# Attention on one latent value tile for all heads, with a value product for each pair of heads, and the first exponentials inside the last projection

## The edit

The values of the heads are no longer computed ahead. The latents are brought back to rows (`latents_back`: four products of 64 columns a group, one copy a group) into `cK`, one tile of 65 columns for each key tile, and the attention of every head multiplies with it. The value weights are applied to the attended latents instead: in periods 15 to 27, 29 and 31 one product of 512 columns (`value_pair`) takes the transposed output of two heads through block-diagonal weights `wv_b`, VectorE copies it back into `woL`; the sixteenth pair comes in the third stage. The queries are projected at key tiles 3 and 7 of a period instead of 4 and 9. The last group's projection is cut into halves, with the scores of the first three groups of three between them; the first four groups share one PSUM buffer (`buf`), while the other buffer's banks still serve the first stage. ScalarE normalises two tiles more than before, VectorE two fewer. The third projection changes places with the transposes beside it.

The diff, cut to its core (semaphore names, addresses and unchanged neighbours are left out):

```diff
+NG0 = 4
+PAIR_AT = tuple(range(NH - 1, NH + 12)) + (2 * NH - 3, 2 * NH - 1)
...
-ACT_NORM = (6, 10, 14)
+ACT_NORM = (6, 7, 10, 11, 14)
+X_USES = [("R", 0), ("M", 0), ("M", 1), ("R", 1), ("C", 0), ("R", 2), ("C", 1)]
 X_AT = {use: k for k, use in enumerate(X_USES)}
+N_X = len(X_USES)
...
+        wv_b = kmem.take("wv_b", [128, NH * 64])
+        b1 = kmem.at
         cT = kmem.take("cT", [128, SEQ])
-        Vsb = [kmem.take(f"V{rt}", [128, 1040]) for rt in range(RT_F)]
+        cK = kmem.take("cK", [128, RT_F * 65])
+        kmem.take("spare", [128, 14500])
...
+        def buf(e):
+            return 0 if e < NG0 else (e + 1) % NS
...
-            for rt in range(RT_F):
-                pl.memset(Vsb[rt][:, :].rearrange("p (h c) -> p h c", c=65)[:, :, 64:65],
-                          1.0).then_inc(p_V1, 1)
+            pl.memset(cK3[:, :, 64:65], 1.0).then_inc(p_V1, 1)
+            pl.memset(wv_b[:, :], 0.0).then_inc(p_V1, 1)
+            pl.wait_ge(p_V1, 2)
             pl.memset(ones_b[:, :], 1.0).then_inc(p_row, 1)
             pl.memset(brow_b[:, :], 0.0).then_inc(p_row, 1)
...
             pl.wait_ge(t_PB, RT_F // GR)
+            for ph in range(2):
+                pl.dma_start(
+                    out=wv_b[ph * 64:(ph + 1) * 64, :].rearrange("p (a c) -> p a c", c=128)[
+                        :, :, ph * 64:(ph + 1) * 64],
+                    in_=wkvbv_d.rearrange("p (a b c) -> p b a c", b=2, c=64)[:, ph, :, :]).then_inc(d_wv, 16)
             pl.dma_start(out=wo_b[:, :].rearrange("p (t c) -> p t c", c=D),
                          in_=wo_d.rearrange("(t p) c -> p t c", p=128)).then_inc(d_wo, 16)
...
+            def squares(g, ps):
                 if g == 0:
                     te.wait_ge(p_blk, 3)
                 te.wait_ge(a_sq, g + 1)
-                wait_x(k)
-                te.matmul(psX[k % 2][:, :], blk_f[:, :], sq[:, :], start=True,
-                          stop=True).then_inc(t_X, 1)
-            def values(rt):
-                if rt == 0:
-                    te.wait_ge(d_wkvbv, 16)
-                te.wait_ge(v_ct, rt // GR + 1)
-                for half in range(2):
-                    k = X_AT["V", rt, half]
-                    wait_x(k)
-                    te.matmul(psX[k % 2][:, :], cT[0:64, rt * 128:(rt + 1) * 128],
-                              wkvbv_b[:, half * 512:(half + 1) * 512], start=True,
-                              stop=True).then_inc(t_X, 1)
+                te.matmul(ps[:, :], blk_f[:, :], sq[:, :], start=True, stop=True).then_inc(t_X, 1)
+            def latents_back(g, ps):
+                te.wait_ge(v_ct, g + 1)
+                for j in range(GR):
+                    rt = g * GR + j
+                    mm = te.matmul(ps[:, j * 64:(j + 1) * 64], cT[0:64, rt * 128:(rt + 1) * 128],
+                                   ident_b[0:64, 0:64], start=True, stop=True)
...
-            def first_query(h):
-                te.matmul(psP[h][:, 0:512], wqbaug_b[:, h * 192:h * 192 + 128], rqT[:, 0:512],
+            def first_query(h, ps_a, ps_b):
+                te.matmul(ps_a, wqbaug_b[:, h * 192:h * 192 + 128], rqT[:, 0:512],
                           start=True, stop=True).then_inc(t_Qa, 1)
-                te.matmul(psP[h][:, 512:1024], wqbaug_b[:, h * 192 + 128:h * 192 + 256], rqT[:, 0:512],
+                te.matmul(ps_b, wqbaug_b[:, h * 192 + 128:h * 192 + 256], rqT[:, 0:512],
                           start=True, stop=True).then_inc(t_Qb, 1)
...
             te.wait_ge(d_ident, 16)
             for rt in range(RT_F):
                 g = rt // GR - 1
-                if g >= 0 and rt % GR == 0:
+                if g == 2 and rt % GR == 0:
+                    transposes(rt)
                     project_a(g)
-                transposes(rt)
-                if g >= 0 and rt % GR == 0:
+                elif g >= 0 and rt % GR == 0:
+                    project_a(g)
+                    transposes(rt)
                     project_b(g)
+                else:
+                    transposes(rt)
                 if g >= 0 and rt % GR == 1:
-                    squares(g)
+                    wait_x(X_AT["R", g])
+                    squares(g, psX[X_AT["R", g] % 2])
                 if rt == GR + 3:
                     merge_qk(0)
                     merge_qk(1)
-                if rt >= 2 * GR:
-                    values(rt - 2 * GR)
-            values(RT_F - 2 * GR)
-            values(RT_F - 2 * GR + 1)
+                if g >= 1 and rt % GR == 2:
+                    wait_x(X_AT["C", g - 1])
+                    latents_back(g - 1, psX[X_AT["C", g - 1] % 2])
+                if g == 2 and rt % GR == 2:
+                    project_b(g)
             te.wait_ge(a_slab, 2 * RT_F)
-            te.wait_ge(x_X, X_AT["M", 1] + 1)
+            te.wait_ge(x_X, N_X)
             te.wait_ge(v_wq, 1)
             te.wait_ge(p_one, 3)
-            first_query(0)
-            first_query(1)
-            project_a(RT_F // GR - 1)
-            values(RT_F - 2 * GR + 2)
-            project_b(RT_F // GR - 1)
-            values(RT_F - 2 * GR + 3)
+            first_query(0, psP[0][:, 0:512], psP[0][:, 512:1024])
+            latents_back(2, psX[1])
+            first_query(1, psP[1][:, 512:1024], psX[0][:, :])
...
+                if i == 2:
+                    mm._wait_ge(v_cK, 2)
                 if i >= 3:
                     mm._wait_ge(v_ob, i - 2)
                 mm.then_inc(t_Qa, 1)
+            def value_pair(pi, ps, queries):
+                c, p = divmod(pi, NH // 2)
+                if pi == 0:
+                    te.wait_ge(d_wv, 32)
+                te.wait_ge(d_ob[pi % NOB], 16 * (pi // NOB + 1))
+                te.wait_ge(v_qx, queries)
+                if pi == NH - 2:
+                    te.wait_ge(v_ob, 2 * NH - 1)
+                te.matmul(ps, wv_b[:, p * 128:(p + 1) * 128], woL[p][:, c * 512:(c + 1) * 512],
+                          start=True, stop=True).then_inc(t_V, 1)
             def query_b(i):
                 c, h = divmod(i, NH)
...
-                    mm = te.matmul(psS[e % NS][:, j * 512:(j + 1) * 512],
+                    mm = te.matmul(psS[buf(e)][:, j * 512:(j + 1) * 512],
                                    cT[:, kt * 128:(kt + 1) * 128], QX[i % 3][:, :],
                                    start=True, stop=True)
-                    if j == 0 and e >= NS:
+                    if j == 0 and 1 <= e < NG0:
+                        mm._wait_ge(a_exp, e)
+                    elif j == 0 and e > NG0:
                         mm._wait_ge(a_exp, e - NS + 1)
                 mm.then_inc(t_S, 1)
...
+                            te.wait_ge(v_qx, 2)
+                            te.wait_ge(x_X, N_X)
+                            te.wait_ge(v_cK, 1)
+                            te.wait_ge(p_V1, 1)
                         elif i + 1 < 2 * NH:
                             te.wait_ge(v_qx, i + 2)
+                            if i - 1 in PAIR_AT:
+                                te.wait_ge(v_V, PAIR_AT.index(i - 1) + 1)
                         else:
                             te.wait_ge(v_ob, i - 1)
+                    if i == 0 and kt == 3 * GR:
+                        te.wait_ge(v_cK, 2)
                     for t in range(4):
                         mm = te.matmul(psO[i % 2][:, t * 65:(t + 1) * 65],
                                        eS[e % NE][:, j * 512 + t * 128:j * 512 + (t + 1) * 128],
-                                       Vsb[kt][:, h * 65:(h + 1) * 65], start=(kt == 0 and t == 0),
+                                       cK[:, kt * 65:(kt + 1) * 65], start=(kt == 0 and t == 0),
                                        stop=(kt == RT_F - 1), skip_group_check=True)
                     if kt == RT_F - 1:
                         mm.then_inc(t_O, 1)
-                    if kt == 4 and i + 2 < 2 * NH:
+                    if kt == (3 if i >= 1 else 6) and i + 2 < 2 * NH:
                         query_a(i + 2)
-                    if kt == 9 and i + 2 < 2 * NH:
+                    if kt == (7 if i >= 1 else 11) and i + 2 < 2 * NH:
                         query_b(i + 2)
-            te.wait_ge(v_qx, 2)
+                    if kt == 11 and i in PAIR_AT:
+                        value_pair(PAIR_AT.index(i), psO[(i + 1) % 2][:, :], min(i + 3, 2 * NH))
+            project_a(3, range(0, RT_F // 2))
             scores(0)
-            squares(RT_F // GR - 1)
+            project_a(3, range(RT_F // 2, RT_F))
+            scores(1)
+            te.wait_ge(v_cK, 1)
+            squares(3, psX[1])
+            project_b(3, range(0, RT_F // 2))
+            scores(2)
+            project_b(3, range(RT_F // 2, RT_F))
+            te.wait_ge(x_X, N_X + 1)
+            latents_back(3, psX[1])
             te.wait_ge(p_row, 2)
             te.wait_ge(d_rows, 16)
-            te.wait_ge(p_V1, RT_F)
+            attend(0)
+            scores(3)
+            attend(1)
+            te.wait_ge(v_qx, 2)
+            te.wait_ge(v_kp, RT_F // GR)
```

(180 more changed lines are left out.)

3 lines of the change are left out of this document (removed).

## What the kernel has to compute

```python
x = x + _layernorm(_L0_attn_ref(_layernorm(x), ...))
x = x + _layernorm(_L0_ffn_ref(_layernorm(x), ...))      # dense 2048x2048 plus gated LoRA
# in _L0_attn_ref: 16 heads, latents of 64, q and k of 64 + 64 (rope), v of 64
ckv = hidden_states @ wkv_a
compressed_kv, k_pe = ckv[..., :64], ckv[..., 64:]
kv = rms_norm(compressed_kv, kv_a_norm_w) @ wkv_b         # per head: 64 of k_nope, 64 of v
attn = softmax(q @ k^T * 128**-0.5)
out = attn @ v                                            # per head, 64 columns
return out.transpose(0, 2, 1, 3).reshape(b, s, 16 * 64) @ wo
```

## The kernel as it stood

| | before |
|---|---|
| time, median of 3 runs | 592.46 us (591.67 to 593.69) |
| profiled execution: its own time | 590.92 us |
| its span, slowest of 8 cores | 589.4 us (581.0 to 589.4) |
| TensorE matmul busy | 485.5 us (82%) |
| ScalarE busy | 331.1 us (56%) |
| VectorE busy | 318.0 us (54%) |
| chain that ended last, by engine | ACT 42%, PE 41%, DMA 6%, DVE 6% |

### One profiled run, no edit

How to read it: one execution, slowest core, us unless ns; L and a number is a source line. 1 busy time by engine, 2 the same in 40 slices (tenths; PEclk the granted TensorE clock), 3 DMA queues, 4 the chain that set the end, 5 groups by cost and what they waited for, 6 DMA issues and landing times.

```text
span 589.4 us, 10335 instructions; the slowest of 8 cores (581.0 to 589.4 us)
## 1 busy us (share of the span) xinstructions
PE 485.5 (82%) x4032; PEld 258.0 (44%) x4032; DVE 318.0 (54%) x574; ACT 331.1 (56%) x362; POOL 23.9 (4%) x58
## 2 busy tenths in 40 slices
PE   0345859597999999999999998948999999999974
PEld 0222534232555555555555555423444444444431
DVE  3738983254444444444444442483768557676643
ACT  1326574836999999999999999110202102112022
POOL 3230000015000000000000000000000000000000
PEclk9999687777999999999999999979999999999988
DMA  8997710009999980000000004521323341123111
GB/s 254 253 248 264 222 64 1 1 1 143 166 180 180 171 142 10 11 11 10 11 10 11 11 10 152 187 73 37 118 61 144 96 118 73 36 79 100 38 71 71
DMA packets 35168, 56.57 MB, mean 96 GB/s; under 512 B 26800, under 2 KB 26800, under 8 KB 31024
## 3 DMA queue, kind: packets, MB, share of 16 engines
q1 hardware_dynamic: 30688, 39.86, 22.3%
q0 software_dynamic: 4432, 16.06, 16.4%
HBM read 57.29 MB, written 8.39 MB: 111 GB/s over the span
## 4 chain that ended last, share of the span: by engine, by line
ACT 42%; PE 41%; DMA 6%; DVE 6%; issue 3%; DVEq 0%; SPq 0%; ACTq 0%
ACT eS L790 38%; PE psF L636 18%; PE psW L613 8%; DMA xtmp<-x_full 6%; PE psA L443 3%; PE psP L429 2%; PE psX L478 2%; PE psB L450 2%; DVE st L868 1%; PE psF L649 1%; PE psF L646 1%; ACT slab L708 1%; PE psW L627 1%; ACT lnb L719 1%; PE psS L552 1%
## 5 line engine op out<-in xcount | busy, mean ns | idle before, releaser
L790 ACT ACTIVATE eS<-psS 128x1536 bf16<-128x1536 f32 x171 | 230.5, 1517 | 6.2 <-PE psS L552 6.1
L552 PE MATMUL psS<-QX,cT 128*128 128x512 bf16 x512 | 141.8, 386 | 15.0 <-ACT eS L790 14.8
L636 PE MATMUL psF<-Wt,lnT 128*128 128x512 bf16 x512 | 118.0, 386 | 3.8 <-DVE xr L1082 3.8
L575 PEld LDWEIGHTS psO<-V,eS 128*128 128x128 bf16 x2048 | 88.8, 98 | 45.5 <-issue 1.6
L575 PE MATMUL psO<-V,eS 128*128 128x65 bf16 x2048 | 96.4, 193 | 0.8 <-ACT eS L790 0.8
L636 PEld LDWEIGHTS psF<-Wt,lnT 128*128 128x128 bf16 x512 | 50.5, 99 | 65.1 <-issue 8.0
L429 PE MATMUL psP<-ident_b,lnb 128*128 128x128 bf16 x256 | 24.3, 271 | 46.3 <-DVE lnb L883 34.2
L552 PEld LDWEIGHTS psS<-QX,cT 128*128 128x128 bf16 x512 | 37.8, 98 | 54.8 <-ACT eS L790 28.9
L613 PE MATMUL psW<-wo_b,woL 128*128 128x512 bf16 x224 | 49.5, 379 | 4.0 <-ACT a_sb L820 3.9
L868 DVE BATCH_NORM_STATS2 st<-xtmp 128x6 f32<-128x512 f32 x64 | 39.5, 679 | 21.1 <-DMA xtmp<-x_full 21.1
L927 DVE CAST QX<-psO 64x512 bf16<-64x512 f32 x30 | 20.5, 683 | 55.2 <-PE psO L535 55.2
(11 more groups left out here) (111 smaller groups left out, 400.0 us busy)
## 6 DMA issues: line engine op xcount, KB each, us to landing
xtmp<-x_full SPq DMA_DIRECT2D x16, 1024.0 KB, 11.7
Wt<-wt POOLq DMA_DIRECT2D x16, 512.0 KB, 52.9
xr<-x_full SPq DMA_DIRECT2D x8, 1024.0 KB, 6.1
out<-xr SPq DMA_DIRECT2D x7, 1024.0 KB, 3.9
wo_b<-wo POOLq DMA_DIRECT2D x1, 4096.0 KB, 31.0
wqkva_b<-wqkva POOLq DMA_DIRECT2D x1, 1024.0 KB, 15.6
out<-xr SPq DMA_DIRECT2D x4, 256.0 KB, 2.2
agw_b<-agw POOLq DMA_DIRECT2D x1, 544.0 KB, 74.8
```

Source lines behind the costliest of these rows:

```text
L552: mm = te.matmul(psS[e % NS][:, j * 512:(j + 1) * 512], cT[:, kt * 128:(kt + 1) * 128], QX[i % 3][:, :], start=True, stop=True)
L575: mm = te.matmul(psO[i % 2][:, t * 65:(t + 1) * 65], eS[e % NE][:, j * 512 + t * 128:j * 512 + (t + 1) * 128], Vsb[kt][:, h * 65:(h + 1) * ...
L636: te.matmul(psF[:, c * 512:(c + 1) * 512], lnT2[q % 2][:, t * 128:(t + 1) * 128], Wt_sb[t][:, c * 512:(c + 1) * 512], start=(t == 0), stop ...
L790: ac.activation(eS[e % NE][:, 0:n], psS[e % NS][:, 0:n], AF.Exp, scale=SCALE).then_inc(a_exp, 1)._wait_ge(t_S, e + 1)
```

## Expected

ScalarE was taken to bound the attention, so an earlier steady flow sets the gain: 7 plus 10 us, together 17, less 1 us in the flow and about 0.7 us in the third stage, giving 577 us, range 568 to 587 us.

## Timing with the edit

Run time went down by 3.3%.

The changed kernel takes 572.88 us, median of 4 runs (572.3 to 574.05), beside 592.07 us of the kernel before: a ratio of 0.967 (95% interval 0.965 to 0.970), 19.2 us less. The profiled execution has a span of 570.8 us (589.4 before); its cores lie between 568.3 and 570.8 us (581.0 to 589.4 before).

A forecast was written before the change was run, and what follows sets the result against it.

The forecast's parts named there:

- ScalarE sets the pace of the attention: From 160 us to the attention's end: ScalarE busy 90.00 of 90 us, 68 exponentials, 1.32 us each; earlier steady flow counts.
- The transposes, and with them the first queries, come 7 us earlier: First stage: without value products and ScalarE copies, less two added normalisations, the transposes end 7 us earlier.
- The seventh exponential comes 19 us after the first queries, not 29.2: Start of attention: no last-group values between scores, first exponentials beside the halved last projection; another 10 us gained.
- The closer queries and the pairs cost 1 us: Attention periods: a 0.4 us pair product still fits on TensorE, but little room remains for VectorE; 1 us in all.
- the mechanism that the prediction named for the other side: Chained free-buffer waits stall TensorE half a microsecond or more in 28 periods; with smaller start gain 596 us; slower: 0.05.
- The last pair costs 0.7 us in the third stage: Third stage: the last pair's product and copy stand there and add about 0.7 us.
- 17 less 1.7 us: Whole kernel: 7 and 10 us gained before the steady flow, together 17, less 1 us in attention and about 0.7 behind.
- the gain at the start: Before the steady flow of exponentials: 7 us from earlier transposes and 10 us behind the first queries, together 17 us.
- the loss in the flow: In the attention: closer queries and pair products leave VectorE little room, put at 1 us in all.

## Review

### Why the prediction was right, and which of its terms were not

The prediction was 577 us, faster; measured were 572.88 us, ratio 0.967 (0.965 to 0.970). **The main cause is that the value products and their copies left the first stage.** With sixteen of these products and copies put back alone the kernel took 588.3 us, 15.4 of the 19.2 us that the change gives, although the new order of the first stage stayed as it was; the values left out in the old order were not run.

- *ScalarE sets the pace of the attention, so an earlier steady flow is what counts.* Right. Before, the last 165 exponentials ran without a break in 221.84 us, 1.345 us each (the prediction's 1.32 also counts those cut off at the ends of its window). The seventh started 28.0 us earlier after the change (148.56 to 120.54 us).
- *The transposes, and with them the first queries, come 7 us earlier: the part of the value work that stood on the chain, less two normalisations more on ScalarE.* The direction was right, the term too small: 17.4 us on the slowest cores (first queries at 101.98 instead of 119.38 us), 14.8 by the medians of the eight. The estimate was made from the busy time of these products and copies, and that does not give their cost. The products alone put back cost 2.6 us, the copies alone 4.1 us, both 15.4 us. In program order each value product waits for the copy of the product two before it, and each copy stands on ScalarE ahead of normalisations, slab copies, squares and inverse roots that TensorE waits for, so the two queues hold each other up. But waiting is the smaller part: of the 9.2 us by which both together delay the first queries beyond their sum, 2.7 us are longer waits, and 6.5 us are longer busy time of TensorE, which needs 43.54 us for the products that it does in 37.22 us with the products alone, at a granted clock of 0.72, not 0.83. That the clock fell because of the waits fits their order in time and was not shown by a run of its own. The prediction had no term for the clock.
- *The seventh exponential comes 19 us after the first queries, not 29.2.* Right: 18.6 us. But the early exponentials are only half of it: with all scores behind the whole last projection the kernel took 577.9 us, 5.0 more. The other half I put down to the values of the last group, which before stood between the scores; no run put them back, so that part is argued and not shown.
- *The closer queries and the pairs cost 1 us, since a product of 0.4 us fits into a period.* Wrong by a factor of seven: 7.0 us. The busy time fits, TensorE has 79.83 of 90 us busy after the change; the waits do not. With all pair products and their copies left out the 165 exponentials took 224.72 us instead of 228.87, and with the query products at their old key tiles as well 221.85. So 4.1 us are the pairs, whose products wait up to 0.6 us for VectorE's turned query (leaving them out takes away their own 0.4 us of TensorE each as well, so the wait alone is not priced), and 2.9 us the two query products four tiles apart instead of five, where VectorE's two steps on the first product (0.68 and 0.69 us) are not done when the second is due. This was the mechanism that the prediction named for the other side, half a microsecond in each of 28 periods, at half that price.
- *The last pair costs 0.7 us in the third stage.* Not shown. The slowest core took 2.4 us more there, but the kernel with the values put back, which has the last pair in the same place, took 218 us behind its last exponential (from 368.9 to 586.9 us), less than the 219.0 of before. With no pair at all it was 219.3 to 221.1 us on the eight cores, beside 218.7 to 221.3 with them, and by the medians 0.6 us less. In a spread of 2 us the term of 0.7 is neither borne out nor refuted, and where the rest of the 2.4 us comes from stays open.

Predicted was 17 less 1.7 us; measured 28.0 less 7.0 less 2.4, or 18.6 us of span (25.2, 7.0 and 1.5 by the medians of the eight cores). That the time came out only 4 us below the forecast is in part luck: the gain at the start was put some 8 to 11 us too low and the loss in the flow 6 us too low, and the two errors partly cancelled.

### What to carry to other kernels

Where two engines hand small products and copies to each other through two buffers, among other work, the length of these products and copies does not tell what leaving them out gives; here both together cost 1.6 to 2.3 times what they cost one by one, added. Look then at the granted clock and the busy time of the other work as well as at the waits. And where an engine has 8% of its time free, as TensorE in the attention before the change, ask not whether one more instruction fits, but whether what it waits for is done when its turn comes in the queue: the query and pair products, each with a short wait, cost ScalarE 7 us in all, and TensorE's busy time did not show it. Attending with one narrow latent tile for all heads cost the flow nothing (221.85 us for the 165 exponentials, 221.84 before); applying the value weights in the pairs, where they stand, cost 4.1 us, and the places of the queries 2.9 us.

### What the runs showed of the hardware

From 60 us to the first queries TensorE stood still for 16.7 of 59.3 us before the change, at a granted clock of 0.73, and for 9.2 of 42.0 us after it, at 0.80. The stretch from 90 to 100 us (columns: us, PE, PEld, DVE, ACT and POOL busy, granted clock, DMA), before:

```profile
90.00:100.00 10.00, 8.83 (x41) 3.87 (x41) 2.03 (x4) 4.18 (x8) 0.00 (x0) 0.66 0.01 2
```

and after:

```profile
90.00:100.00 10.00, 9.50 (x77) 5.34 (x75) 0.85 (x2) 6.66 (x10) 0.00 (x0) 0.99 0.00 1
```

0.66 is a mixture of the two levels, 1.2 and 2.4 GHz. After the change the clock was at the lower one from 80 to 90 us (0.50), rose while TensorE was busy without a break with the first half of the third group's projection (86.09 to 91.65 us), and stayed at 1.00 to the end of the attention; before, it lay at 0.67 again from 110 to 120 us. Eight products of 512 columns of the last projection took 1.74 us at 1.00, 0.22 us each; the first queries before took 0.43 us each where they follow one another. The Trainium skill, page "TensorE: Matmul & The Clock Gate", section "Wait — 56ns, not 53.3ns?", gives 426.7 and 215.7 ns from start to start for 512 columns at the two levels; the traces agree. With products and copies put back the mean granted clock of the eight cores lies at 0.949 to 0.957, as before (0.949 to 0.958); with only one of the two put back at 0.960 to 0.972, as after the change (0.964 to 0.971).

The exponentials of 128x1536 take 1.45 us alone and 1.345 us from start to start in the unbroken row. The Trainium skill, page "ScalarE: Activation LUTs", section "What ACT_TABLE_LOAD costs", gives 186 ns and 0.833 ns per element for an activation with immediate scale and bias, and an overlap of some 93 ns back to back: by it, as an estimate, 1.47 us alone, where the trace has 0.02 us less, and 1.37 us in a row, where the trace has 0.03 us less.
